# Attention of a transformer block, reordered: denominators into a bank of the scores, the second norm's root inside a tile, one slot of projection weights

## The chip, the core and the metric

One NeuronCore of a Trainium2 chip runs the whole kernel. Its engines have queues of their own and meet at semaphores: PE multiplies matrices (PEld are its weight loads), DVE, ACT and POOL work on vectors, SP issues DMAs. The metric is device time in microseconds (us) of one launch, lower is better. A difference of 0.5%, some 8 us here, is about what a measurement of this kernel can tell from no change.

## The reference

A block on x of shape 8 x 1024 x 256, float32. Two layer norms, each scaled and shifted by values made from a conditioning vector; a causal linear attention of 16 heads of 16 channels; and a feed-forward part with 32 routed experts and a shared one. The part that the change touches, per batch row:

```python
h = layernorm(x) * (1 + ca) + sa
q, k, v = split_heads(h @ W_qkv.T)
q, k = (elu(q) + 1) * D ** -0.5, elu(k) + 1
num = causal(q @ k.T) @ v             # as a scan over chunks with a state S
den = causal(q @ k.T).sum(-1)         # as q . running_sum(k)
x = x + ga * ((num / max(den, 1e-6)) @ W_out.T)
h2 = layernorm(x) * (1 + cb) + sb     # goes to DRAM for the experts
logits = h2 @ gate_w                  # choose the expert of each token
```

Then the tokens are ranked by expert, and the shared and the routed experts run.

## The kernel before

The function `attention` walks 8 batch rows of 1024 tokens (here called batches 0 to 7), each in TB = 8 tiles of 128 tokens; two tiles are a pair p. Every engine runs its own copy of the loop nest: `batches` calls `body` for batches 0 and 1, then a hardware loop `Fori` of three rounds with two batches in each, then a last `body` in which only the work that lags behind is left (the tail). No scheduler moves anything: the order of each engine is the order in which its `body` is written.

On PE tile i does this, in order: the scores of the tile (`scores`, four banks `pS4`), a transpose (`x_transpose` of the next pair's normed rows on an even tile, `k_rows` on an odd one), the output projection of tile i-2 (`project`), the key projection on an odd tile (`qk` into `pQ`), the numerators and the state of tile i-1 (`sums`), transposes of the second norm's rows of the batch before (`h2_transpose`, tiles 3 to 6), the query projection and the spread of the denominators on an even tile (`qk`, `spread_denominators`) or the value projection on an odd one (`v`), and router logits (`logits`, tiles 3 to 6). Every float32 product with weights is three matmuls of parts hi and lo, in `mm3` (L85 to L87).

The denominators of a pair need a chain over three engines. PE multiplies `qz` (POOL) by `blocks` (`denominators`, into a piece of bank `pN`), DVE clamps and inverts (`invert`), ACT widens them (`den_wide`), PE transposes that into the first bank of `pS4` (`spread_denominators`), and ACT copies it out (`den_all`). That bank has first to be read by DVE's causal mask (`sc_masked`); the scores of the next tile write it again and wait for `den_out`.

The output of a tile goes from DVE (`o`) to ACT (`o_hi`) to DVE (`o_lo`) to PE (`project`), and back to DVE, which adds it to `X1` and takes the moments of the second norm (`mean2`). Once per batch, in tile 2, DVE makes the root of all moments of the batch before (`rsqrt`, 12 small linked instructions, and `shift2`). After that ACT norms a pair per tile (`norm2`), POOL scales, shifts and stores it, PE transposes it and makes logits, DVE fetches them (`LG`). In batches 0 and 1 DVE also takes the first norm's `moments` of later batches, three row blocks per tile.

The projection weights are multiplied by the batch's `ga`, and split in `wo_hi` and `wo_lo`, once per batch in tile 0; there are two slots of them, which is why the loop has two batches in a round.

## Time and profile before

| | us |
|---|---|
| median of 3 runs (1604.77 to 1612.58) | 1606.84 |
| the profiled execution | 1613.77 |
| its span, first to last instruction | 1612.2 |
| attention, first scores to the end of the tail | 41.9 to 741.0 |
| the tail alone | 701.1 to 741.0 |

The profiled execution lies 6.9 us above the median of the runs and 1.6 us above its own span. Attention is 43% of the span; what follows starts when its last logits have been fetched. In a profile a matmul row lasts until its modelled end, so that rows of PE overlap, and an idle time in brackets is what the engine stood still ahead of a row, with the instruction that ended it.

### The profile page before, as it was taken

Reading aid. Unit: us, or ns where it says so; the run is one execution under the profiler, and the core shown is the slowest. Engines: PE = TensorE matmul, PEld = TensorE weight load, DVE = VectorE, ACT = ScalarE, POOL = GpSimd, SP = SyncE. Lnnn points to the kernel's source line nnn. Section 1 sums busy time; section 2 is a strip of 40 time slices with the busy share of each in tenths; the row PEclk is TensorE's granted clock in tenths of the full one; section 3 lists DMA queues with packets and bytes.
Section 4 is the critical chain, followed back from the end, with each engine's and each line's share of the span. In section 5 each row is a group of like instructions: output and inputs, shape, how many; then the busy total and the mean of one; then the engine's idle time right before and its main releaser. Section 6 shows DMA issues by size and latency. Waiting matters only on the chain. (4 is left out here: it accounts for less than half of the span.)

```text
span 1612.2 us, 31674 instructions
## 1 busy us (share of the span) xinstructions
PE 1357.6 (84%) x10036; PEld 1150.1 (71%) x10037; DVE 758.4 (47%) x1467; ACT 645.9 (40%) x1149; POOL 837.2 (52%) x632
## 2 busy tenths in 40 slices
PE   4888888988898888852798959988999889978997
PEld 2767767777787777751577848877878778757886
DVE  3676666565656565645577622211212112114666
ACT  2464555565656555632232213322323223222332
POOL 2444546474647465643036766456654654605664
PEclk8798898999899989975799979999999999998998
DMA  6600200101010201002224443444443444413543
GB/s 202 211 2 8 79 2 24 64 33 57 21 67 22 68 21 67 21 27 78 79 85 160 156 166 125 169 143 132 167 166 123 166 157 143 157 44 110 164 138 108
DMA packets 94678, 158.42 MB, mean 98 GB/s; under 512 B 7512, under 2 KB 72536, under 8 KB 94304
## 3 DMA queue, kind: packets, MB, share of 16 engines
q1 hardware_dynamic: 59872, 99.70, 18.4%
q0 software_dynamic: 11008, 33.57, 6.4%
q10 hardware_dynamic: 23680, 23.60, 4.5%
q8 instruction: 72, 1.18, 0.3%
q14 instruction: 46, 0.38, 0.1%
HBM read 103.85 MB, written 52.99 MB: 97 GB/s over the span
## 5 line engine op out<-in xcount | busy, mean ns | idle before, releaser
L1459 POOL TENSOR_TENSOR w_hi<-raw,nought 128x1024 fp32r<-128x1024 f32 x64 | 121.2, 1894 | 184.7 <-DMA raw<-in_rw 172.0
L1596 DVE TENSOR_TENSOR r_prod<-r_U,r_act_g 128x512 f32<-128x512 f32 x84 | 58.1, 692 | 271.5 <-ACT r_act_g L1558 264.1
L1515 PE MATMUL r_D<-w_down,aT 128*128 x672 | 159.2, 380 | 1.6 <-ACT r_ys L1572 1.6
L672 POOL TENSOR_SCALAR q_even_odd<-qT,parity 128x512 f32<-128x512 f32 x66 | 106.5, 1624 | 93.8 <-DVE qT L752 93.2
L1461 POOL TENSOR_TENSOR w_lo<-raw,w_hi 128x1024 fp32r<-128x1024 f32 x64 | 151.8, 2371 | 5.0
L1558 ACT ACTIVATE r_act_g<-r_G 128x512 f32<-128x512 f32 x84 | 50.2, 597 | 252.2 <-PE r_U L87 252.2
L695 POOL TENSOR_SCALAR_AFFINE_SELECT A<-A 128x1536 f32<-128x1536 f32 x64 | 101.1, 1580 | 83.1 <-ACT A L629 82.9
L1515 PEld LDWEIGHTS r_D<-w_down,aT 128*128 128x128 f32 x672 | 121.2, 190 | 15.2 <-issue 2.2
L1074 POOL DMA_INDIRECT slot_rows<-s_to_scale,s_where x64 | 71.8, 1122 | 86.3 <-DVE s_where L1225 68.4
L85 PE MATMUL r_G<-w_hi,x_lo 128*128 x168 | 77.0, 459 | 36.9 <-POOL w_lo L1461 30.7
L441 PE MATMUL pS<-q_even_odd,kT 32*128 32x256 f32 x1024 | 76.0, 411 | 29.2 <-ACT den_all L649 22.5
L1590 DVE TENSOR_TENSOR x_lo<-r_X,x_hi 128x256 fp32r<-128x256 f32 x84 | 35.7, 425 | 129.4 <-ACT x_hi L1549 129.3
L629 ACT ACTIVATE A<-pS 128x1536 f32<-128x1536 f32 x64 | 92.3, 1442 | 0.0
L1108 POOL DMA_INDIRECT s_got<-slot_results,s_where x64 | 69.0, 1078 | 43.5 <-POOL s_where L1105 43.5
L1170 ACT ACTIVATE s_act_g<-s_pG 128x512 f32<-128x512 f32 x64 | 38.3, 599 | 132.4 <-PE s_pU L87 132.4
L85 PE MATMUL pQ<-h_hi,wq_lo 128*128 128x256 f32 x264 | 82.9, 314 | 9.2 <-DVE h_lo L738 6.3
L85 PE MATMUL pO<-wo_hi,o_lo 128*128 128x256 f32 x128 | 44.4, 347 | 51.2 <-DVE o_lo L778 29.6
L85 PE MATMUL s_pY<-sw_hi,s_a_lo 128*128 128x256 f32 x256 | 74.9, 293 | 14.8 <-DVE s_gated L1211 11.3
L711 POOL TENSOR_TENSOR h2s<-xn,sc 128x512 f32<-128x512 f32 x32 | 41.5, 1298 | 78.6 <-ACT xn L582 78.6
L86 PE MATMUL pQ<-h_lo,wq_hi 128*128 128x256 f32 x264 | 78.5, 297 | 0.0
L490 PE MATMUL pN<-A,v_pad 128*32 128x128 f32 x2048 | 78.3, 300 | 0.0
L87 PE MATMUL pQ<-h_hi,wq_hi 128*128 128x256 f32 x264 | 78.2, 296 | 0.0
(214 smaller groups left out, 3975.1 us busy)
## 6 DMA issues: line engine op xcount, KB each, us to landing
raw<-in_rw SPq DMA_DIRECT2D x64, 512.0 KB, 5.4
w_down<-in_rw SPq DMA_DIRECT2D x32, 512.0 KB, 3.7
slot_rows<-X SPq DMA_DIRECT2D x24, 512.0 KB, 5.7
r_rows<-slot_rows ACTq DMA_DIRECT2D x44, 256.0 KB, 2.9
slot_results<-r_ys ACTq DMA_DIRECT2D x42, 256.0 KB, 2.9
X<-in_x SPq DMA_DIRECT2D x8, 1024.0 KB, 12.5
h_rows<-h POOLq DMA_DIRECT2D x32, 256.0 KB, 2.6
s_rows<-h_rows SPq DMA_DIRECT2D x16, 512.0 KB, 4.5
```

The source lines that it names most:

```text
L85: pe.matmul(out, lhs[1], rhs[0], start=start, stop=False, **kw)
L86: pe.matmul(out, lhs[0], rhs[1], start=False, stop=False, **kw)
L87: return pe.matmul(out, lhs[0], rhs[0], start=False, stop=stop, **kw)
L441: mm = pe.matmul(pS4[:, j, c * 2 * P:(c + 1) * 2 * P].rearrange("p (h l) -> p h l", h=2), kT[p % 2][r, c, l], q_even_odd[p % 2][r, c, :, l ...
L490: mm = pe.matmul(pN[32 * j:32 * j + 32, 0, c, :], v32, A[i % 2][:, j, c * 2 + eo, :], start=i % TB == 0 and c == 0 and eo == 0, stop=True, ...
L629: act.activation(A[i % 2][:, 1:4, :, :].rearrange("p n h l -> p n (h l)"), pS4[:, 1:4, :], ACT.Copy).then_inc(s["sc_copied"], 1)
L672: ins = pool.tensor_scalar(q_even_odd[p % 2][:, :, h, :], qT[p % 2][:, :, :], parity[:, h:h + 1], None, ALU.mult)
L695: pool.affine_select(out=a, in_=a, compare_op=ALU.is_ge, fill=0.0, base=0, pattern=[[0, 12], [1, P]], channel_multiplier=-1).then_inc(s["s ...
L1074: pool.indirect_dma_start(out=xs_d, out_offset=bass.IndirectOffsetOnAxis(ap=where[n][:, t:t + 1], axis=0), in_=to_scale[n][:, t, :], in_of ...
L1459: pool.tensor_tensor(w_hi[:, k, w], raw[k][:, w], nought[:, :].broadcast_to([P, W3]), ALU.add).then_inc(w_lead, 1)
L1461: pool.tensor_tensor(w_lo[:, k, w], raw[k][:, w], w_hi[:, k, w], ALU.subtract).then_inc(w_ready, 1)
L1515: mm = pe.matmul(pD[:, 0:E], aT[k % 2][:, j, :], w_down[:, bass.ds(slot, 1), j * E:(j + 1) * E].rearrange("p a w -> p (a w)"), start=j == ...
```

## The change

1. `denominators` no longer stands inside `sums` but ahead of it, writes into the first bank of `pS4` and waits for the mask of the pair's first tile. `invert` on DVE follows `split` directly. `spread_denominators` on PE stands ahead of the query projection, and ACT copies `den_all` ahead of the query's exponent and relu.
2. On DVE `o` of a tile stands ahead of the state `S`, and on odd tiles both stand ahead of the running sum of k (`sum_k`), which was ahead of them.
3. The root of the second norm moves from ahead of the mask of tile 2 to the end of tile 2, ahead of `q_sum`. It reads `mean2_kept`, a new copy of the moments. `norm2`, POOL's part, the transposes and the logits each come one tile later. On even tiles `norm2` stands ahead of `den_wide`, on odd tiles ahead of `v_rows`.
4. On ACT the first `norm` of an odd tile stands ahead of `h2T` and `v_rows`.
5. The fetch of the logits (`LG`) stands ahead of `q_sum`; it was the last of a tile.
6. There is one slot of projection weights. `wo_hi` and `wo_lo` are made in tile 1, once the last projection of the batch before is done. The loop has one batch in a round: six rounds, from batch 2 to 7.

The core of the diff. The loop:

```diff
-        body(0, True, False, 0)
-        body(1, False, False, 1)
-        with eng.Fori(1, B // 2) as m:
-            for k in range(2):
-                body(m * 2 + k, False, False, k)
-        body(B, False, True, 0)
+        body(0, True, False)
+        body(1, False, False)
+        with eng.Fori(2, B) as b:
+            body(b, False, False)
+        body(B, False, True)
```

PE:

```diff
-            def denominators(b, p, start=False):
+            def denominators(b, p):
                 wait(pe, "qz_done", pairs(b, p))
-                wait(pe, "den_ok", pairs(b, p - 1))
+                wait(pe, "sc_masked", tiles(b, 2 * p))
...
+                    if i % 2 == 0 and not last:
+                        denominators(b, p)
                     if not behind(1):
-                        sums(b, i - 1, (b, p) if i % 2 == 0 and not last else None)
-                    elif i == 0 and not last:
-                        denominators(b, 0, start=True)
-                    if 3 <= i < 3 + PB and not first:
-                        u = i - 3
+                        sums(b, i - 1)
+                    if 4 <= i and not first:
+                        u = i - 4
...
                         if i % 2 == 0:
+                            spread_denominators(b, p)
                             qk(b, p + 1, 0, "q_done", ("h32_done", pairs(b, p + 1)))
-                            spread_denominators(b, p)
```

ACT, where the weights and the norm of an odd tile are made:

```diff
-                        if i == 0:
+                        if i == 1:
                             wait(act, "wo_scaled", b + 1)
-                            wait(act, "pr_done", tiles(b - 2, TB - 1))
-                            act.activation(wo_hi[slot][:, :, :], wo_gated[:, :, :], ACT.Copy).then_inc(s["wo_led"], 1)
+                            wait(act, "pr_done", tiles(b - 1, TB - 1))
+                            act.activation(wo_hi[:, :, :], wo_gated[:, :, :], ACT.Copy).then_inc(s["wo_led"], 1)
+                    if 3 <= i < 3 + PB and i % 2 == 0 and not first:
+                        norm2(b - 1, i - 3)
```

DVE:

```diff
-                    if i == 2 and not first:
-                        wait(dve, "mv2", tiles(b - 1, TB - 1))
-                        wait(dve, "xn2_done", pairs(b - 2, PB - 1, 2))
-                        rsqrt(dve, rstd2[:, :], mean2[:, :, 1], work2[:, :], bits2[:, :], s["newton2"], (b - 1) * NEWTON_OPS)
-                        dve.scalar_tensor_tensor(shift2[:, :], mean2[:, :, 0], -1.0, rstd2[:, :], ALU.mult, ALU.mult).then_inc(s["norm2_ready"], 1)
...
                         if i % 2 == 0:
                             split(b, p + 1)
+                            invert(b, p)
+                    if i == 2 and not first:
+                        wait(dve, "mv2", tiles(b - 1, TB - 1))
+                        dve.tensor_copy(mean2_kept[:, :, :], mean2[:, :, :]).then_inc(s["mean2_kept"], 1)
...
                         k_sum(b, p + 1, i)
-                        sum_k(b, p + 1)
...
+                    if i % 2 and not last:
+                        sum_k(b, p + 1)
+                    if i == 2 and not first:
+                        wait(dve, "mean2_kept", b)
+                        wait(dve, "xn2_done", pairs(b - 2, PB - 1, 2))
+                        rsqrt(dve, rstd2[:, :], mean2_kept[:, :, 1], work2[:, :], bits2[:, :], s["newton2"], (b - 1) * NEWTON_OPS)
+                        dve.scalar_tensor_tensor(shift2[:, :], mean2_kept[:, :, 0], -1.0, rstd2[:, :], ALU.mult, ALU.mult).then_inc(s["norm2_ready"], 1)
+                    if 4 <= i and not first:
+                        u = i - 4
+                        wait(dve, "lg_done", pairs(b - 1, u))
+                        dve.tensor_copy(LG[:, bass.ds((b - 1) * TB + 2 * u, 2), :], pO[:, 0:2 * X].rearrange("p (t x) -> p t x", t=2)).then_inc(s["lg_out"], 1)
                     if i % 2 == 0 and not last:
                         q_sum(b, p + 1, i)
```

Three places show the order that results. The first is PE in an even tile without logits. Before, from the projection on (`L459` are the denominators, `L479`, `L490` and `L497` are `sums`; the twelve rows of the query projection, L85 to L87, follow, and then `L468`, the spread):

```order
L87 MATMUL pO<-wo_hi,o_hi 128x256
L479 MATMUL pN<-qT,S 128x128 x2
L459 MATMUL pN<-blocks,qz 128x8 x4
L490 MATMUL pN<-A,v_pad 32x128 x16
L497 MATMUL pSt<-v_pad,krow 128x128 x2
L85 MATMUL pQ<-h_hi,wq_lo 128x256
```

And with the change (`L461` the denominators, `L469` the spread):

```order
L87 MATMUL pO<-wo_hi,o_hi 128x256
L461 MATMUL pS<-blocks,qz 128x8 x4
L480 MATMUL pN<-qT,S 128x128 x2
L489 MATMUL pN<-A,v_pad 32x128 x16
L496 MATMUL pSt<-v_pad,krow 128x128 x2
L469 MATMUL pS<-ident,den_wide 128x128 x4
L85 MATMUL pQ<-h_hi,wq_lo 128x256
```

The denominators moved ahead of all of `sums`, the spread ahead of the query projection, which now is the last of the tile.

The second is DVE from an odd tile's key (`kT`) into the even tile behind it, in batch 0 (there `stats` and `mean` are the first norm's moments). Before:

```order
L744 SCALAR_TENSOR_TENSOR kT<-ek,rk 128x512
L759 COPY k_carry<-k_sums 128x2
L762 SCALAR_TENSOR_TENSOR k_sums<-kT,k_carry,zero_row 128x256 x2
L809 TENSOR_TENSOR S<-pSt,blocks 128x256
L816 TENSOR_TENSOR o<-pN,den_all 128x256
L175 BN_STATS stats<-X 128x6 x3
L178 BN_AGGR mean<-stats 128x2 x3
L778 TENSOR_TENSOR o_lo<-o,o_hi 128x256
```

And with the change:

```order
L745 SCALAR_TENSOR_TENSOR kT<-ek,rk 128x512
L810 TENSOR_TENSOR o<-pN,den_all 128x256
L812 TENSOR_TENSOR S<-pSt,blocks 128x256
L760 COPY k_carry<-k_sums 128x2
L763 SCALAR_TENSOR_TENSOR k_sums<-kT,k_carry,zero_row 128x256 x2
L175 BN_STATS stats<-X 128x6 x3
L178 BN_AGGR mean<-stats 128x2 x3
L779 TENSOR_TENSOR o_lo<-o,o_hi 128x256
```

`o` and `S` moved ahead of the carry and the two scans; the next tile's `o_lo` now stands behind the scans.

The third is ACT in an even tile with a pair of the second norm (`xn` here is `norm2`'s). Before, from the copy of the scores to the next tile's `o_hi`:

```order
L629 ACTIVATE A<-pS 128x1536
L639 ACTIVATE h2T<-pO 128x512
L644 ACTIVATE den_wide<-den_rec 128x512
L602 ACTIVATE eq<-pQ 128x512
L603 ACTIVATE rq<-pQ 128x512
L649 ACTIVATE den_all<-pS 128x512
L582 ACTIVATE xn<-X,shift,rstd 128x256 x2
L619 ACTIVATE o_hi<-o 128x256
```

And with the change:

```order
L626 ACTIVATE A<-pS 128x1536
L579 ACTIVATE xn<-X,shift,rstd 128x256 x2
L640 ACTIVATE den_wide<-den_rec 128x512
L645 ACTIVATE h2T<-pO 128x512
L652 ACTIVATE den_all<-pS 128x512
L599 ACTIVATE eq<-pQ 128x512
L600 ACTIVATE rq<-pQ 128x512
L616 ACTIVATE o_hi<-o 128x256
```

`norm2` moved from the tile's end to ahead of `den_wide`, and the query's `eq` and `rq` moved to the end, where the next tile's `o_hi` stands right behind them.

## Rows read from the trace of the kernel before

**Rows 1.** Batches 1, 4, 7: us, busy us of each engine (instructions), PE clock, DMA.

```profile
115.10:207.40 92.30, 75.06 (x765) 66.17 (x765) 63.23 (x166) 48.13 (x81) 47.08 (x35) 0.87 0.12 38
377.00:461.20 84.20, 74.39 (x764) 65.53 (x764) 48.69 (x104) 46.47 (x78) 44.63 (x33) 0.88 0.13 42
...
625.00:701.10 76.10, 65.52 (x765) 57.26 (x764) 48.02 (x106) 47.87 (x81) 46.87 (x35) 1.00 0.06 19
```

**Rows 2.** The same for tiles 0, 2, 4, 6, 7 of batch 7.

```profile
624.96:634.78 9.82, 7.78 (x91) 6.45 (x91) 4.93 (x13) 7.63 (x14) 5.11 (x4) 1.00 0.01 3
...
641.96:652.53 10.57, 7.93 (x91) 6.51 (x91) 7.53 (x27) 7.08 (x13) 3.19 (x2) 1.00 0.01 2
...
662.26:672.46 10.20, 8.81 (x103) 7.84 (x103) 6.11 (x15) 7.89 (x15) 7.05 (x6) 1.00 0.08 28
...
682.23:693.45 11.22, 8.80 (x103) 7.82 (x103) 7.50 (x15) 7.90 (x15) 6.40 (x6) 1.00 0.17 48
693.45:701.10 7.65, 7.57 (x90) 6.61 (x90) 4.63 (x12) 3.20 (x5) 5.04 (x4) 1.00 0.01 2
```

**Rows 3.** Timeline, batch 3, tiles 0 and 1: start, duration, instruction, [idle before].

```profile
299.14 0.66 PE L401 MATMUL pQ<-ident,xn 128*128 128x128 f32 x4 [0.59 <-ACT xn L572]
...
300.10 0.38 PE L85 MATMUL pO<-wo_hi,o_lo 128*128 128x256 f32 x1 [0.30 <-DVE o_lo L778]
...
305.71 0.65 PE L468 MATMUL pS<-ident,den_wide 128*128 128x128 f32 x4 [0.31 <-ACT den_wide L644]
305.97 0.59 ACT L603 ACTIVATE rq<-pQ 128x512 f32<-128x512 f32 x1
...
306.59 0.69 DVE L752 SCALAR_TENSOR_TENSOR qT<-eq,rq 128x512 f32<-128x512 f32 x1 [1.39 <-ACT rq L603]
...
307.22 1.15 PE L441 MATMUL pS<-q_even_odd,kT 32*128 32x256 f32 x16 [0.86 <-ACT den_all L649]
...
308.71 0.36 PE L85 MATMUL pO<-wo_hi,o_lo 128*128 128x256 f32 x1
```

**Rows 4.** Timeline, end of that tile 1: key, scans, next scores, `qz`.

```profile
312.56 0.69 DVE L744 SCALAR_TENSOR_TENSOR kT<-ek,rk 128x512 f32<-128x512 f32 x1 [1.41 <-ACT rk L603]
...
313.49 1.39 DVE L762 TENSOR_TENSOR_SCAN k_sums<-kT,k_carry,zero_row 128x256 f32<-128x256 f32 x2
...
314.41 1.15 PE L441 MATMUL pS<-q_even_odd,kT 32*128 32x256 f32 x16
...
314.80 0.40 DVE L809 TENSOR_TENSOR S<-pSt,blocks 128x256 f32<-128x256 f32 x1
314.97 1.28 POOL L678 TENSOR_TENSOR qz<-qT,k_sums 128x512 f32<-128x512 f32 x1 [2.31 <-DVE k_sums L762]
```

**Rows 5.** Timeline, tile 2 of batch 3: first and last of the root's 13.

```profile
316.77 0.17 DVE L65 TENSOR_SCALAR work<-mean 128x8 f32<-128x8 f32 x1
...
319.19 0.17 DVE L783 SCALAR_TENSOR_TENSOR shift<-mean,rstd 128x8 f32<-128x8 f32 x1
```

**Rows 6.** PE's loop branches, attention and shared part: ns min/median/max.

```profile
L362 PEldq COMPARE_BRANCH  x3: 83/4852/4889, 371.6 to 699.1; - x3
...
L1021 PEldq COMPARE_BRANCH  x2: 83/160/237, 891.3 to 932.0; - x2
```

**Rows 7.** Busy time from branch to branch: attention, shared.

```profile
371.58:535.38 163.80, 140.06 (x1529) 122.88 (x1530) 97.04 (x209) 95.91 (x162) 93.82 (x68) 0.94 0.13 44
891.27:931.99 40.72, 37.51 (x210) 32.46 (x209) 25.48 (x35) 11.79 (x18) 30.61 (x31) 0.96 0.48 155
```

**Rows 8.** Timeline: PE's first scores behind the loop's branch.

```profile
376.96 1.15 PE L441 MATMUL pS<-q_even_odd,kT 32*128 32x256 f32 x16 [3.37 <-issue]
```

**Rows 9.** Timeline, batch 0: the first norm's moments in a tile.

```profile
98.39 1.07 DVE L175 BATCH_NORM_STATS2 stats<-X 128x6 f32<-128x256 f32 x3
```

**Rows 10.** Timeline, tail: a pair's norm, and POOL waiting for it.

```profile
718.75 1.08 ACT L582 ACTIVATE xn<-X,shift,rstd 128x256 f32<-128x256 f32 x2
...
719.93 1.25 POOL L711 TENSOR_TENSOR h2s<-xn,sc 128x512 f32<-128x512 f32 x1 [1.79 <-ACT xn L582]
```

More of the change, by code:

```diff
@@ L152, in attention @@
     wo_raw, wo_gated = sb("wo_raw", [P, EC, E]), sb("wo_gated", [P, EC, E])
-    wo_hi, wo_lo = [sb(f"wo_hi{n}", [P, EC, E], F32R) for n in range(2)], [sb(f"wo_lo{n}", [P, EC, E], F32R) for n in range(2)]
+    wo_hi, wo_lo = sb("wo_hi", [P, EC, E], F32R), sb("wo_lo", [P, EC, E], F32R)
     gate = sb("gate", [P, EC, X])
@@ L372, in _, with body @@
             zero = X1[:, NT:NT + 4, :]
-            def body(b, first, last, slot):
+            def body(b, first, last):
                 if not first:
@@ L515, in logits, with body @@
                 mm.then_inc(s["lg_done"], 1)
-            def body(b, first, last, slot):
+            def body(b, first, last):
                 for i in range(TB):
@@ L610, in v_rows, with body @@
                                pQ[:, :].rearrange("p (j e d) -> p j e d", j=2 * HP, e=2), ACT.Copy).then_inc(s["v_out"], 1)
-            def body(b, first, last, slot):
+            def body(b, first, last):
                 for i in range(TB):
@@ L645, in body @@
                                            ACT.Copy).then_inc(s["den_widened"], 1)
-                            elu_parts(b, p + 1, "q_done", eq, rq, ("q_el", pairs(b, p)), "q_parts")
+                    if 4 <= i and not first:
+                        wait(act, "ht_done", pairs(b - 1, i - 4))
+                        wait(act, "lg_done", pairs(b - 1, i - 5))
+                        act.activation(h2T[:, :, :, :].rearrange("p t c l -> p (t c l)"), pO[:, :], ACT.Copy).then_inc(s["h2T_out"], 1)
+                    if 3 <= i < 3 + PB and i % 2 and not first:
+                        norm2(b - 1, i - 3)
+                    if not last:
+                        if i % 2 == 0:
                             wait(act, "den_spread", pairs(b, p))
@@ L649, in body @@
                             act.activation(den_all[p % 2][:, :, :, :].rearrange("p t c l -> p (t c l)"), pS4[:, 0, :], ACT.Copy).then_inc(s["den_out"], 1)
+                            elu_parts(b, p + 1, "q_done", eq, rq, ("q_el", pairs(b, p)), "q_parts")
                         else:
                             v_rows(b, p + 1, i)
-                            norm(b, p + 2)
-                    if 2 <= i < 2 + PB and not first:
-                        norm2(b - 1, i - 2)
             norm(0, 0)
@@ L678, in q_times_sums, with body @@
                 pool.tensor_tensor(qz[p % 2][:, :, :], qT[p % 2][:, :, :], k_sums[:, :, :], ALU.mult).then_inc(s["qz_done"], 1)
-            def body(b, first, last, slot):
+            def body(b, first, last):
                 for i in range(TB):
@@ L691, in body @@
                             spread_q(b, p + 1, tiles(b, i - 2))
+                        if i == 1:
+                            wait(pool, "wo_led", b + 1)
+                            wait(pool, "pr_done", tiles(b - 1, TB - 1))
+                            apart(pool, noted, b)
+                            pool.tensor_tensor(wo_lo[:, :, :], wo_gated[:, :, :], wo_hi[:, :, :], ALU.subtract).then_inc(s["wo_ready"], 1)
                         wait(pool, "sc_copied", tiles(b, i))
@@ L770, in invert, with body @@
                 dve.reciprocal(den_rec[:, :, :], den[:, :, :]).then_inc(s["den_inv"], 1)
-            def body(b, first, last, slot):
+            def body(b, first, last):
                 for i in range(TB):
@@ L828, in body @@
                             first_norm(dve, lo, lo + 3 * TB + 4 * b, (2 + b) * NEWTON_OPS)
-                    if 3 <= i < 3 + PB and not first:
-                        u = i - 3
-                        wait(dve, "lg_done", pairs(b - 1, u))
-                        dve.tensor_copy(LG[:, bass.ds((b - 1) * TB + 2 * u, 2), :], pO[:, 0:2 * X].rearrange("p (t x) -> p t x", t=2)).then_inc(s["lg_out"], 1)
             split(0, 0)
```

60 lines of the change are left out of this document (23 added, 37 removed).

## Prediction

> **What bounds the kernel now.** I read the busy time by batch first, then by tile, then the timeline of two tiles. The attention part runs alone, and the next part starts on its last logits, so what it gains or loses the kernel gains or loses. In batch 7 PE is busy 65.5 of 76.1 us, DVE 48.0, ACT 47.9, POOL 46.9 [rows 1]. So PE sets the pace, and the 10.6 us in which it stands still are what another order can win in a batch. The reader is to see two more things in [rows 1]. Batch 7 had PE's clock at 1.00 throughout; batch 4, the same work, had 0.88 and took 84.2 us. Of the two levels, 1.2 and 2.4 GHz, 0.88 means 0.12 x 2 x 84.2 = 20.2 us at the lower, and these cost 84.2 - 76.1 = 8.1 us: 0.40 us per us. Batch 1 (0.87, 24 us at the lower level) took 92.3; batches 2 and 6 read like 1 and 4, batches 3 and 5 like 7. That makes about 88 us at 1.2 GHz, worth some 35 us.
>
> By tile [rows 2] the idle time is busy against length: 2.0 us in tile 0, 2.6 in tile 2, 1.4 in tile 4, 2.4 in tile 6, nothing in tiles 1 (7.2 us, between the rows of 0 and 2) and 7, some 0.9 in tiles 3 and 5 (9.7 and 9.8 us). An even tile is where PE waits: in tile 0 for the next pair's normed rows 0.59, for `o_lo` 0.30, for `den_wide` 0.31 and, ahead of the next scores, for `den_all` 0.86 [rows 3], together 2.06 us.
>
> **The change, part by part: the plain even tile.** `norm` ahead of `v_rows` makes the normed rows early: 0.59 goes. The query projection now lies between the spread and the next scores, so `den_all` (one copy on ACT, about as long as the 0.59 of `rq`) is done under it: 0.86 goes. The spread's wait for `den_wide` 0.31 may stay or go; the chain in front of it starts earlier, but ACT still copies the scores first. What is new: DVE runs the scans behind `o` and `S`. After the key (ends 313.25 in [rows 4]) come `o` and `S`, 0.40 each, the carry, 0.2 with its wait, and both scans, 1.39: to 315.65, which is 1.25 after the next scores began (314.41). Then `o_lo` 0.43, and PE can project at 1.8, where it could at 1.5 (307.22 to 308.71 in [rows 3]): a wait of 0.3 as before. `qz` lasts 1.28 from the same scans, so the denominators start 2.6 after the scores, just behind the projection. I take 9.82 - 2.06 + 0.4 = 8.1 us.
>
> **The plain odd tile** pays. The query's `rq` ended 0.66 ahead of these scores (306.56 against 307.22); now the projection is the tile's last work on PE, and two ACT passes of 0.59 end some 1.3 behind the scores' start. `q_sum` (0.69) and `o_lo` (0.43) stand behind them on DVE, so the projection starts at 2.6 instead of 1.5: 7.2 + 1.1 = 8.3 us. The pair: 16.4 against 17.0.
>
> **Tiles 2 and 3.** The root, 13 instructions from 316.77 to 319.36, 2.6 us [rows 5], leaves its place ahead of the mask, so tile 2 becomes a plain even tile: 8.1 instead of 10.6. At the tile's end it has `q_sum` behind it, which waits for `rq` anyway; the root ends some 0.9 later than that, and POOL's spreading of q and PE's next projection wait with it: 7.2 + 1.1 + 0.9 = 9.2 for tile 3, which also loses its logits work (9.7 before). The copy to `mean2_kept` is a small DVE instruction like those of the root, 0.2, with no one behind it but the residual sum.
>
> **Tiles 4 to 7.** `norm2` ahead of `den_wide` on an even tile puts a pair's norm, 1.08 [rows 10], into the chain of denominators; PE has the second norm's transposes ahead of the spread, and I leave it 0.7 of waiting, plus the 0.3 of `o_lo`: 8.8 busy + 1.0 = 9.8 for tiles 4 and 6 (10.2 and 11.2 before). Tile 5 keeps 0.25 of waiting: its logits lie behind the query projection, which gives `rq` its time: 9.05 (9.8 before). Tile 7 takes over one set of transposes and logits, 8.8 - 7.57 = 1.2, and 0.25: 9.1 (7.65 before).
>
> The eight: 8.1 + 8.3 + 8.1 + 9.2 + 9.8 + 9.05 + 9.8 + 9.1 = 71.4 against 76.1. **-4.7 us per batch, -28 for batches 2 to 7.** Bounds: nothing, where POOL's work on the same data holds DVE up; -9, where almost all of the 10.6 goes.
>
> **Batches 0 and 1** carry moments, 1.4 us per tile: 1.07 for the statistics [rows 9], 0.3 for their aggregation. They stood behind `o`; now they stand behind the scans on odd tiles and behind `q_sum` on even ones, each time ahead of an `o_lo` that PE already waits for. Added to the tiles above that is about 2.5 a pair: some +6 net of the gain in batch 0, where all tiles are plain; in batch 1 the 92.3 less 0.40 x 24 is 82.7 at the upper clock, against 71.4 + 10: -2. **+4** (0 to +12).
>
> **The loop.** PE's branch back to the loop's head took 4.85 and 4.89 us, and the one that falls through 0.08 [rows 6]; PE's queue covers a part, and 3.37 us of standing still are left [rows 8]. Two rounds' ends are taken now, five then: 3 x 3.4 = **+10**. One round has 1529 matmuls and 1530 weight loads now [rows 7], half of it then. The shared part's round of 210 and 209 branches in 0.24 [rows 6, 7]. So the cost of a body of some 1530 lies between 0.2 and 4.9; I take the upper end, as its length is four times the cheap one's and half of the dear one's. The Trainium skill speaks against the change here: "Runtime: NRT & Kernel Launch", section Instruction fetch mechanics, says that a taken branch whose target is outside the fetched window stalls for a fetch, and prefers unrolling; this trace agrees with 4.85 against 0.24. The same section gives PE room for 2048 instructions; by that figure, as an estimate, a body of 1530 would still be held and the branches be cheap, the first rival below.
>
> **The weights.** `wo_hi` moves into tile 1 of ACT, between the copy of the scores and the key's exponent, which waits for PE there; `wo_lo` stands ahead of POOL's select, whose result is wanted a tile later. Nothing; were that cover gone, a split of one copy and one POOL pass, 2 us per batch. The earlier fetch of `LG` stands ahead of `q_sum`, which waits for `rq` about as long: nothing.
>
> **The clock.** Less waiting inside tiles favours the higher level, more gaps at rounds' ends the lower. Batch 4, which follows such a gap, fell; batch 7, which does not, did not. The gap's own fall must stay. Bounds: 17 us at 1.2 GHz, one fall of 3.4 (as long as the gap) per round's end, or batch 4's 20.2 in each of six batches and 24 in batch 1, 145 us; at 0.40 that is 7 and 58 us against 35 now. I take 70 us, nearer to today's 88: **-7**.
>
> **The tail.** `norm2` of the odd pairs no longer stands behind `h2T`, where POOL waited 1.79 [rows 10]: two of three steps win that, the copy costs 0.2: **-3**.
>
> Sum: -28 + 4 + 10 - 7 - 3 = -24, so 1613.8 - 24 = 1590 for an execution like the profiled one. That lies 6.9 above the median of the runs, so **1583**.
>
> **The rivals.** (1) *Rounds' ends are cheap.* A body half as long is still at hand: five branches cost 0.2 each, the two gaps of now go as well, and the falls behind them. -17 and some -8 more: 1558. For it: the short loops' 0.24. Against: 1530 is no short loop. (2) *The clock, and slower.* Each batch from 3 on now follows a gap, as 4 and 6 did, which fell and took 8.1 more each, while 3, 5 and 7 followed none and never fell. If the gap brings these falls with it, the clock's share is +23 instead of -7, the sum +6, and with an order gain of 3 a batch +16: 1623. It decides once a batch loses more to the clock than the 4.7 that its order wins. For it: that pattern; against: 4 and 6 repeat each other almost to the tenth, which makes them one piece of evidence, and batches 1 and 2 lost as much with no gap ahead of them. (3) *The order gives nothing*: the odd tile's new wait eats the even tile's gain, as it nearly does in the plain pair, and the kernel stays at 1607 or so.
>
> **How the numbers follow.** The forecast 0.44, rival 1 0.18, rival 2 0.22, rival 3 0.16. More than 0.5% faster is below 1598.8: most of the forecast (0.40), rival 1, and 0.05 of the rest: 0.63. Slower, over 1614.9: three quarters of rival 2 and 0.02: 0.19. Within 0.5%: 0.18. The range takes in rival 1 with a further 10 us and rival 2's centre: 1548 to 1623; the forecast's own is 1568 to 1600.
>
> **What would show it.** A batch without falls near 71 us between first scores, and 3.4 more where a branch lies; tile 2 near tile 0; the scores of odd tiles without a wait for `den_all`; a projection in odd tiles that waits about 1 us for `o_lo`; five PE branches of about 4.9 us; batch 0 some 6 us longer. It would be wrong if the branches are short, if the clock falls in every batch, or if DVE ops stretch beside POOL.

## The result, and the profile after

| | before | after |
|---|---|---|
| median, 4 runs each, us | 1609.71 (1604.77 to 1615.11) | 1546.35 (1537.90 to 1551.21) |
| the profiled execution | 1613.77 | 1551.21 |
| attention, first scores to its end | 41.9 to 741.0 | 40.5 to 676.9 |

The change makes the kernel faster: 0.960 of before, 95% interval 0.954 to 0.966. The forecast was 1583; 1546.35 lies 1.7 us below the range. All of the gain is in and ahead of attention: in the profiled executions attention is 62.7 us shorter and starts 1.4 sooner, while what follows takes 1.6 longer. Ratios here and below leave out executions more than 1.5% above the fastest of the same kernel (three of the ten of `before_root_late` among them), and medians are of all.

Busy time by stretch, batches 0 to 7 and then the tail, as in [rows 1] (us, PE, PEld, DVE, ACT, POOL busy with instructions, PE's clock, DMA):

```profile
40.49:119.64 79.15, 64.52 (x666) 55.55 (x665) 48.83 (x146) 41.79 (x67) 31.87 (x22) 0.87 0.30 102
119.64:202.56 82.92, 69.24 (x765) 60.85 (x764) 56.68 (x166) 49.18 (x83) 46.74 (x35) 0.94 0.13 43
202.56:280.60 78.04, 70.61 (x766) 61.14 (x765) 52.70 (x124) 48.48 (x82) 45.53 (x34) 0.93 0.12 41
280.60:352.05 71.45, 65.80 (x765) 57.05 (x764) 49.17 (x106) 48.50 (x82) 46.60 (x34) 1.00 0.14 48
352.05:425.56 73.51, 69.02 (x766) 59.88 (x765) 48.86 (x106) 48.51 (x82) 46.59 (x34) 0.95 0.14 46
425.56:498.44 72.88, 66.99 (x766) 58.55 (x765) 49.16 (x106) 48.41 (x82) 47.21 (x34) 0.98 0.13 46
498.44:570.37 71.93, 67.41 (x766) 58.24 (x765) 49.32 (x106) 48.49 (x82) 46.60 (x34) 0.98 0.14 47
570.37:642.40 72.03, 67.51 (x765) 58.32 (x764) 49.18 (x106) 48.57 (x82) 46.59 (x34) 0.98 0.07 23
642.40:676.90 34.50, 16.07 (x100) 13.34 (x100) 7.78 (x33) 6.96 (x14) 15.44 (x17) 0.64 0.12 37
```

Batch 3 ran at the upper clock throughout and took 71.45 us; batch 7 of before, at the same clock, took 76.1 [rows 1]. The clock column also shows a second gain: share below 1.00, times 2, times the length gives 10.0 + 10.9 + 0 + 7.4 + 2.9 + 2.9 + 2.9 = 37 us at 1.2 GHz in batches 1 to 7, where before had about 88.

The tiles of batch 3, which answer [rows 2]:

```profile
280.60:288.71 8.11, 7.49 (x92) 6.45 (x91) 5.28 (x12) 4.46 (x7) 4.24 (x3) 1.00 0.13 43
288.71:296.44 7.73, 7.15 (x89) 6.09 (x88) 4.52 (x10) 5.90 (x10) 5.58 (x4) 1.00 0.00 0
296.44:305.26 8.82, 7.73 (x93) 6.52 (x92) 7.33 (x16) 5.12 (x8) 3.64 (x3) 1.00 0.00 0
305.26:314.52 9.26, 7.60 (x93) 6.55 (x92) 6.84 (x23) 6.37 (x11) 4.61 (x3) 1.00 0.00 0
...
333.69:343.08 9.39, 9.13 (x105) 7.81 (x104) 5.67 (x12) 6.62 (x12) 7.94 (x7) 1.00 0.08 28
343.08:352.05 8.97, 8.82 (x103) 7.90 (x102) 6.73 (x12) 5.98 (x11) 6.26 (x5) 1.00 0.75 256
```

PE's loop branch, for [rows 6] (ns, least, median, most), and one round from branch to branch, for [rows 7]:

```profile
L363 PEldq COMPARE_BRANCH  x6: 76/208/232, 279.2 to 641.0; - x6
```

```profile
279.23:350.68 71.45, 65.80 (x767) 57.05 (x766) 49.17 (x107) 48.51 (x81) 46.60 (x34) 1.00 0.14 48
```

With 767 matmuls and 766 weight loads in a round a taken branch costs 0.2 us, not 4.9. The first scores of a round, where [rows 8] has 3.37 us of standing still, have no idle time ahead of them now. PE in tiles 0 to 2 of batch 3, for [rows 3] (start, duration, instruction, idle before it and what ended that):

```profile
282.95 0.38 PE L85 MATMUL pO<-wo_hi,o_lo 128*128 128x256 f32 x1 [0.62 <-DVE o_lo L779]
...
286.75 0.60 PE L469 MATMUL pS<-ident,den_wide 128*128 128x128 f32 x4
...
288.71 1.15 PE L441 MATMUL pS<-q_even_odd,kT 32*128 32x256 f32 x16
...
291.06 0.36 PE L85 MATMUL pO<-wo_hi,o_lo 128*128 128x256 f32 x1 [0.39 <-issue]
...
299.02 0.36 PE L85 MATMUL pO<-wo_hi,o_lo 128*128 128x256 f32 x1 [0.86 <-issue]
```

The waits for `den_wide` (0.31) and `den_all` (0.86) of [rows 3] are gone; what is left is the projection's wait for `o_lo`, 0.4 to 0.9 us in each of these tiles. (An idle time marked `issue` ends with no instruction that the profile names; `o_lo` ends 0.1 us ahead of both.)

In the tail POOL waits for a norm between two pairs once, as in [rows 10], and not between the others, and the tail is 34.5 us instead of 39.9:

```profile
663.04 1.26 POOL L712 TENSOR_TENSOR h2s<-xn,sc 128x512 f32<-128x512 f32 x1 [2.20 <-ACT xn L579]
```

### The profile page after: what moved, and what is told of

Same layout as the page of the kernel before. It is cut to its first block and busy times, and to the rows that moved or that the text cites. A ratio compares the mean times of both kernels' runs of the same rounds, so it can differ in the third digit from the quotient of the medians.

```text
span 1549.7 us, 31761 instructions
## 1 busy us (share of the span) xinstructions
PE 1341.1 (87%) x10035; PEld 1134.1 (73%) x10037; DVE 755.2 (49%) x1475; ACT 650.1 (42%) x1149; POOL 836.7 (54%) x632
## 5 line engine op out<-in xcount | busy, mean ns | idle before, releaser
L673 POOL TENSOR_SCALAR q_even_odd<-qT,parity 128x512 f32<-128x512 f32 x66 | 102.6, 1567 | 121.2 <-DVE qT L753 120.7
L85 PE MATMUL r_G<-w_hi,x_lo 128*128 x168 | 76.8, 457 | 34.9 <-POOL w_lo L1463 32.1
L85 PE MATMUL s_pY<-sw_hi,s_a_lo 128*128 128x256 f32 x256 | 75.5, 295 | 15.5 <-DVE s_gated L1213 12.0
L679 POOL TENSOR_TENSOR qz<-qT,k_sums 128x512 f32<-128x512 f32 x33 | 42.9, 1300 | 80.1 <-DVE k_sums L763 80.1
L85 PE MATMUL pO<-wo_hi,o_lo 128*128 128x256 f32 x128 | 41.7, 326 | 50.4 <-issue 39.8
L85 PE MATMUL pQ<-h_hi,wq_lo 128*128 128x256 f32 x264 | 81.0, 307 | 4.5 <-DVE h_lo L739 2.5
L87 PE MATMUL pQ<-h_hi,wq_hi 128*128 128x256 f32 x264 | 77.9, 295 | 0.0
L1177 ACT ACTIVATE s_a_hi<-s_prod 128x512 fp32r<-128x512 f32 x64 | 40.5, 632 | 83.8 <-DVE s_prod L1200 82.1
```

The lines of the kernel that those rows point to most:

```text
L85: pe.matmul(out, lhs[1], rhs[0], start=start, stop=False, **kw)
L87: return pe.matmul(out, lhs[0], rhs[0], start=False, stop=stop, **kw)
L673: ins = pool.tensor_scalar(q_even_odd[p % 2][:, :, h, :], qT[p % 2][:, :, :], parity[:, h:h + 1], None, ALU.mult)
```

## The experiments

All were timed beside runs of the kernel before, and the ratio is to these. The two padded kernels ran once each.

| run | what it is | median, us | ratio (95%) |
|---|---|---|---|
| two_batch_rounds | after, rounds of two batches | 1563.23 | 0.976 (0.969 to 0.982) |
| before_one_batch_rounds | before with part 6 alone | 1632.54 | 1.017 (1.010 to 1.024) |
| round_of_1959, round_of_2211 | after, padded matmuls | 1824.48, 2021.21 | one run each |
| before_one_slot | before, weights of part 6 | 1644.38 | 1.021 (1.017 to 1.024) |
| spread_late | after, spread back | 1540.04 | 0.956 (0.952 to 0.959) |
| root_first | after, root back | 1588.91 | 0.986 (0.983 to 0.990) |
| sums_first | after, part 2 undone | 1559.49 | 0.971 (0.965 to 0.977) |
| two_slots | after, part 6 undone | 1554.06 | 0.966 (0.960 to 0.972) |
| root_late | before_one_batch_rounds, root moved | 1627.70 | 1.014 (1.008 to 1.021) |
| before_root_late | before, root moved | 1615.71 | 1.002 (0.997 to 1.006) |
| second_norm_later | root_late and the rest of part 3 | 1564.15 | 0.973 (0.968 to 0.978) |
| before_second_norm_later | before with part 3 alone | 1557.56 | 0.970 (0.965 to 0.975) |
| sooner | after, `o_hi` and `o_lo` sooner | 1538.83 | 0.956 (0.953 to 0.958) |
| late_spread_sooner_o | three steps further | 1539.83 | 0.959 (0.953 to 0.965) |
| late_spread_moments | two steps further | 1528.94 | 0.951 (0.945 to 0.956) |

The theory of the prediction: dear branches, an order that wins 4.7 us a batch, and a clock that hardly moves. The rivals: cheap branches, and a clock that follows the rounds' gaps.

### What a round's end costs

`two_batch_rounds`:

```diff
-        with eng.Fori(2, B) as b:
-            body(b, False, False)
+        with eng.Fori(1, B // 2) as m:
+            for k in range(2):
+                body(m * 2 + k, False, False)
```

> The changed kernel with two batches in a round of the attention loop again (three rounds), all else as changed. Theory (the round's length): PE's branch takes about 4.9 us again at two rounds' ends, PE stands still some 3.4 us there, and the clock falls follow these gaps: batches 4 and 6 are 5 to 8 us longer than 3 and 5; in all +15 to +22 us, ratio to the kernel before 0.97 to 0.975. Rival (the order inside tiles keeps the clock up by itself): the two gaps alone, +7 us, ratio about 0.965, batches 4 and 6 as short as in the changed kernel. Rival (the branch costs nothing to the whole): ratio 0.96, no difference.

PE's branch, and the first scores behind it:

```profile
L363 PEldq COMPARE_BRANCH  x3: 83/5941/6192, 351.6 to 654.6; - x3
```

```profile
358.27 2.09 PE L442 MATMUL pS<-q_even_odd,kT 32*128 32x256 f32 x16 [5.25 <-issue]
```

The dear branch is back, at about 6 us, and 5.25 of it is standing still (5.0 at the other round's end). By the medians the kernel loses 17 us, as the theory said; between the profiled executions it is 12.5, of which the two gaps are 10.2. The falls behind the gaps came out as expected for one of the two only: batch 6 takes 76.5 us instead of 71.9, batch 4 takes 73.1 instead of 73.5. So the round's length makes the branch dear, and the shorter round is worth 12 to 17 us here.

`round_of_1959` has 12 more small matmuls on PE in seven tiles of each batch, into an unread piece of a bank, and `round_of_2211` has 21. Both only lengthen the round:

```diff
+                    for _ in range(12):
+                        pe.matmul(pN[:, 1, 0, 0:HC], ident[:, :], blocks[:, :, 0], start=False, stop=True, skip_group_check=True)
```

> The changed kernel with 84 small extra matmuls per batch on PE, whose result nothing reads, so that a round has about 1959 instructions on PE instead of 1623; it is slower by the extra work, some 20 us a batch at most. Only PE's branch is asked for: by a limit at 2048 instructions it stays at 0.2 us; by a limit near the tested 1623, or one that depends on where the pages lie, it takes 4 to 5 us.

> The same with 147 extra matmuls, about 2211 instructions in a round on PE. By a limit at 2048 instructions PE's branch takes 4 to 5 us; if it stays at 0.2 us the limit lies higher, between 2211 and the 3239 of the kernel before.

The branches of the shorter of the two, and one of its rounds:

```profile
L363 PEldq COMPARE_BRANCH  x6: 79/3388/3704, 369.5 to 914.8; - x6
```

```profile
476.34:585.33 108.99, 102.23 (x935) 91.55 (x934) 46.29 (x106) 48.31 (x81) 46.28 (x34) 0.81 0.10 33
```

The branch is cheap at 767 + 766 matmuls and loads in a round and costs 3.4 us at 935 + 934; with 1058 + 1057 it costs 3.3 to 3.6. So the expectation for the shorter padding, cheap below 2048 instructions, missed, and it goes by a limit between the first two lengths; where the code lies was not varied by itself. (The padding also costs more than expected, 35 us a batch in the shorter kernel.) The Trainium skill, "Runtime: NRT & Kernel Launch", section Instruction fetch mechanics, gives PE room for 2048 instructions; the trace agrees that the changed kernel's round is held, and not that one with some 1,950 records of PE is, if each instruction leaves one. The measurement decides: a round as long as the changed kernel's is held here, one a fifth longer is not.

### Part 6 alone, and its two halves

`before_one_batch_rounds` is the kernel before with one slot of weights, made in tile 1, and one batch in a round.

```diff
-                        if i == 0:
+                        if i == 1:
                             wait(act, "wo_scaled", b + 1)
-                            wait(act, "pr_done", tiles(b - 2, TB - 1))
+                            wait(act, "pr_done", tiles(b - 1, TB - 1))
```

> The kernel before with the loop and the weights of the changed one alone: one batch in a round, one slot of projection weights made in tile 1; the order of all else as before. Theory (the round's length): branches of 0.2 us, no gap of 3.4, and without the gaps batches 4 and 6 stay at the upper clock as 3, 5 and 7 did: 2 x 3.4 + 2 x 8.1 = 23 us less, ratio about 0.985. Rival (the waits inside tiles make the clock fall, the gap has no part in it): 7 us less, ratio 0.995, some batches still with some 20 us at 1.2 GHz.

Both theories missed. The branches are cheap, 0.2 us, and the kernel is slower. Tile 2 of batch 4, and DVE and POOL at its start:

```profile
405.63:418.22 12.59, 9.28 (x92) 7.74 (x92) 9.93 (x29) 7.11 (x13) 3.37 (x3) 0.86 0.00 0
```

```profile
404.80 1.40 DVE L757 COPY k_carry<-k_sums 128x2 f32<-128x2 f32 x1
```

```profile
402.95 1.27 POOL L694 TENSOR_TENSOR wo_lo<-wo_gated,wo_hi 128x512 fp32r<-128x512 f32 x1 [0.91 <-ACT wo_hi L631]
404.18 2.00 POOL L698 TENSOR_SCALAR_AFFINE_SELECT A<-A 128x1536 f32<-128x1536 f32 x1
```

`wo_lo` pushes POOL's select 1.3 us back. DVE's copy of two columns starts beside it and ends with it (404.80 + 1.40 = 406.20 against 404.18 + 2.00 = 406.18); the scans, `o`, `o_lo` and the root stand behind it, and tile 2 takes 12.6 us. The Trainium skill, "SBUF — State Buffer", section SBUF: two separate sides, says that GpSimd and a VectorE instruction that works in a two-port mode, which it gives for an fp32 copy within SBUF, lock a shared port pair against each other for a whole instruction; these rows agree.

`before_one_slot` keeps the rounds of two batches and changes the weights alone.

> The order of before and its rounds of two batches, with one slot of weights: wo_hi and wo_lo in tile 1, as in before_one_batch_rounds, and nothing else. It parts the two things that run changed at once. If the weights' place costs by itself and the long rounds cost their dear branches besides (three times 4.9 us), the two add: 1632.5 + 14.6 = 1647 us, 1.02 to 1.03 of before, and tile 2 lasts 12.6 us in every batch. Rival: the weights' place costs nothing and it was the rounds of one batch that brought the added falls of the clock; then this is before itself, 0.995 to 1.005, tile 2 10.6 us.

It came out as the sum said: the weights' place costs 33 us in the order of before. Against `before_one_batch_rounds` the shorter rounds give back 12 us by the medians and 6 by the ratios, whose intervals overlap. `two_slots` does the opposite on the changed kernel: two slots, tile 0, rounds of two batches.

> The changed kernel with its sixth part undone: two slots of weights, wo_hi and wo_lo in tile 0, two batches in a round. Against two_batch_rounds (1563.2 us), which has the same rounds and one slot. If one slot costs here what it cost in the order of before (33 us), this is 1530 us and the two effects of part 6 cancel or more; if the place is free in this order, as I had priced it, 1555 to 1570 us; and the wait of the changed order in tile 2 (tile 2 at 8.8 to 12.0 us, where the clock falls) goes in the first case and stays in the second.

Tile 2 of its batch 4, and DVE's copy of two columns in it:

```profile
373.74:382.13 8.39, 7.74 (x92) 6.53 (x91) 6.53 (x23) 5.03 (x8) 2.92 (x2) 1.00 0.01 3
```

```profile
373.90 0.15 DVE L761 COPY k_carry<-k_sums 128x2 f32<-128x2 f32 x1
```

It came out between the two cases, at the edge of the second: 1554, some 9 us below `two_batch_rounds`, though the two intervals overlap. Tile 2 is 8.4 instead of 8.8 without and 10.4 to 12.0 with a fall, so one slot seems to cost something in this order too, a quarter of its price in the old one. Part 6 as a whole, which the prediction put at +10 us, wins some 8 here (1554 to 1546), at the edge of what can be told.

### Which part of the order wins

`spread_late` puts the spread behind the query projection again, and `den_all` behind `rq`.

```diff
-                            spread_denominators(b, p)
                             qk(b, p + 1, 0, "q_done", ("h32_done", pairs(b, p + 1)))
+                            spread_denominators(b, p)
```

> The changed kernel with the spreading of the denominators behind the query projection on TensorE and den_all behind elu of the queries on ScalarE, as before the change. If this part of the order carries the shorter even tiles, each even tile gets 0.9 to 1.2 us longer: 32 tiles, +29 to +38 us, 1575 to 1585 us without the clock; if falls of the clock follow the waits inside tiles, some of the 51 us that the change took off the 1.2 GHz stretches come back as well, up to 20 us more (0.98 to 1.0 of before). Rival: the place is free because the wait only moves to another point of the tile: within 0.5% of the changed kernel, 1540 to 1555 us.

Batch 3, and the scores of its tile 1:

```profile
278.11:349.96 71.85, 65.50 (x766) 57.33 (x765) 47.90 (x106) 48.15 (x82) 47.53 (x34) 1.00 0.14 48
```

```profile
287.34 1.15 PE L441 MATMUL pS<-q_even_odd,kT 32*128 32x256 f32 x16 [1.32 <-ACT den_all L653]
```

The rival holds. Even tiles are longer (tile 0 takes 9.2 instead of 8.1), odd ones shorter by nearly as much (tile 1 takes 7.2 instead of 7.7), as `rq` ends 8.6 us behind the pair's start instead of 9.3. The batch takes 71.85 instead of 71.45, and the clock does not fall in batches 3 to 7. The new place of the spread and of `den_all` is worth nothing that can be told; the place of `denominators`, the rest of part 1, was not undone alone.

`sums_first` undoes part 2: `sum_k` right behind the key, `S` ahead of `o`.

> The changed kernel with DVE's running sum of k right behind the key again, ahead of o and S, and S ahead of o, as before the change. The scans (1.39 us) then delay o, and with it o_hi, o_lo and the next projection in even tiles, while qz and the denominators come sooner. I priced the new place at 0.3 us of waiting in an even tile, so undoing it alone should cost or win little: 1535 to 1555 us. Rival: late sums were what freed the projection: up to 1 us in each even tile, 1555 to 1580 us.

Some 13 us are lost, at the edge of what the intervals tell. That is the rival's figure, near its lower end, but not its mechanism: plain tile 0 gets shorter with early sums, 7.7 us instead of 8.1. The loss sits in tile 2, which takes 11.2 or 12.8 us in each of batches 2 to 7, always with a fall of the clock; in the changed kernel it is 8.8 without and 10.4 to 12.0 with one. In batch 3, DVE ahead of tile 2 and PE in it:

```profile
300.49 1.40 DVE L760 COPY k_carry<-k_sums 128x2 f32<-128x2 f32 x1
```

```profile
305.05 0.36 PE L85 MATMUL pO<-wo_hi,o_lo 128*128 128x256 f32 x1 [2.18 <-issue]
```

The copy stands beside the POOL select that `wo_lo` pushes back. With early sums `o` is behind the copy, and the projection waits 2.18 us instead of 0.86. So late sums win by taking `o` out from behind a copy that one slot of weights makes dear; no run shows what they are worth with two slots.

`root_first` puts the copy and the root ahead of the mask of tile 2 again.

```diff
+                    if i == 2 and not first:
+                        ...
+                        rsqrt(dve, rstd2[:, :], mean2_kept[:, :, 1], work2[:, :], bits2[:, :], s["newton2"], (b - 1) * NEWTON_OPS)
                     if not last:
                         wait(dve, "sc_done", tiles(b, i))
```

> The changed kernel with the root of the second norm (copy, 12 links, shift) ahead of the mask of scores in tile 2 again. 2.6 to 3.8 us of VectorE stand in front of the mask there; if they sit on the chain of the tile, tile 2 is 2 to 3 us longer in seven batches, +14 to +21 us, 1560 to 1567 us, and if falls of the clock follow such a wait, each batch has one of 3.4 us or more in tile 2 or just behind it, +3 us a batch at most: up to 1588 us. Rival: TensorE has work enough in tile 2 to cover it: within 0.5% of the changed kernel.

Tile 2 of batch 4, and PE in it:

```profile
388.66:405.44 16.78, 11.05 (x91) 9.46 (x90) 10.65 (x27) 5.12 (x8) 3.64 (x3) 0.69 0.00 0
```

```profile
391.25 0.36 PE L85 MATMUL pO<-wo_hi,o_lo 128*128 128x256 f32 x1 [0.85 <-issue]
397.07 1.87 PE L461 MATMUL pS<-blocks,qz 128*128 128x8 f32 x8 [4.88 <-DVE A L790]
```

It costs 42 us, the upper end of the theory with falls of the clock. `denominators` now waits for the mask, which stands behind the root: 4.88 us of waiting, in which the clock falls (0.31 x 2 x 16.78 = 10.4 us at 1.2 GHz). In the old order the denominators did not wait for the mask, PE had a part of the sums ahead of them, and the root had no copy in front of it; that the same root cost less there for these reasons is read from the code, not shown by a run.

`root_late` and `before_root_late` do that one move alone on two older kernels.

> before_one_batch_rounds (the order of before, one slot of weights, one batch in a round: 1632.5 us) with one thing more: the root of the second norm at the end of tile 2, with the copy of the moments, as in the changed kernel. Of the change it lacks the places of the denominators, the spread, den_all, the sums, norm, norm2 and the logits. If the root's place is what the order won (its undoing cost 42 us in the changed kernel), this is some 42 to 60 us faster, 1573 to 1590 us, tile 2 at 9.8 to 10.5 us instead of 12.6, and most of the falls of the clock go. Rival: the gain needs the other places as well; then 1610 to 1630 us.

> The kernel before, untouched but for the root at the end of tile 2 with the copy of the moments. If the root alone carries the gain: tile 2 loses 1.0 to 2.6 us in seven batches, and the falls of batches 1, 2, 4 and 6 (88 us at 1.2 GHz, 35 us) mostly go: 1560 to 1580 us, 0.97 to 0.985. Rival: those falls belong to the dear branches of the rounds of two batches and to the moments, and only the 7 x 1.0 to 2.6 us are won: 1588 to 1600 us.

`root_late` came out at the rival's figure, `before_root_late` above both of its own: the move wins nothing that can be told from no change. ACT and PE at the start of tile 3 of `before_root_late`:

```profile
399.55 1.09 ACT L583 ACTIVATE xn<-X,shift,rstd 128x256 f32 x2 [1.16 <-DVE shift L822]
400.56 0.40 ACT L620 ACTIVATE o_hi<-o 128x256 fp32r<-128x256 f32 x1
```

```profile
402.56 0.36 PE L85 MATMUL pO<-wo_hi,o_lo 128*128 128x256 f32 x1 [2.28 <-issue]
```

`norm2`, at the end of tile 2, waits for the late root with `o_hi` behind it, and PE's projection waits 2.28 us in tile 3. The wait has only moved. So `norm2` has to move as well: `second_norm_later` and `before_second_norm_later` take all of part 3 and the earlier fetch of `LG`, and nothing of parts 1, 2 and 4.

```diff
+                    if 3 <= i < 3 + PB and i % 2 == 0 and not first:
+                        norm2(b - 1, i - 3)
...
-                    if 2 <= i < 2 + PB and not first:
-                        norm2(b - 1, i - 2)
```

> root_late (1627.7 us) with the rest of the second norm a tile later too: norm2 (ahead of den_wide or v_rows instead of at the tile's end), POOL's part, the transposes, the logits and their fetch ahead of q_sum. Denominators, spread, den_all, sums and norm stay as before. root_late lost in tile 3 (12.4 instead of 9.8 us), where ScalarE stood at norm2 for the root with the next tile's o_hi and scores behind it. If the second norm's part is worth its gain only as a whole, this is 1565 to 1590 us, tiles 2 and 3 at 9.6 to 10.8 and 7.7 to 10 us, few falls of the clock. Rival: the order needs the places of the sums and denominators too: 1605 to 1630 us.

> The same part (the whole second norm a tile later) done alone on the kernel before, with two slots of weights in tile 0 and rounds of two batches. If the part carries the gain: 1540 to 1575 us, that is as fast as the changed kernel or nearly, since it keeps the weights' older place. Rival: the falls of the clock stay, and it ends at 1590 to 1610 us.

The second came out as the theory said, the first 1 us below the theory's range: on the kernel before, part 3 with the earlier fetch gives 50 us of the 63. Parts 1, 2 and 4 together are the 18 us from `second_norm_later` to the changed kernel; part 4 was not undone alone. Batches 2 to 4 and 7 of `before_second_norm_later`:

```profile
194.99:273.67 78.68, 69.66 (x765) 61.17 (x764) 50.55 (x123) 48.13 (x82) 44.90 (x33) 0.93 0.12 40
273.67:350.79 77.12, 65.45 (x765) 57.33 (x765) 44.87 (x109) 49.25 (x84) 48.34 (x36) 0.99 0.16 52
350.79:424.10 73.31, 68.00 (x765) 59.41 (x765) 45.31 (x103) 46.87 (x79) 43.50 (x32) 0.96 0.13 44
...
577.59:649.66 72.07, 65.45 (x765) 57.32 (x764) 44.31 (x107) 48.05 (x82) 46.86 (x35) 1.00 0.07 25
```

Batch 7 has no fall and takes 72.1 instead of 76.1: this part is worth 4.0 of the order's 4.65. Batch 4, 20 us at 1.2 GHz in before, is at 0.96, which is 5.9 us. The mechanism shows in tile 6. In the old order (here batch 4 of `before_one_batch_rounds`) ACT has two norms ahead of `o_hi`:

```profile
447.80 1.08 ACT L570 ACTIVATE xn<-X,shift,rstd 128x256 f32 x2
448.78 1.08 ACT L580 ACTIVATE xn<-X,shift,rstd 128x256 f32 x2
449.77 0.40 ACT L617 ACTIVATE o_hi<-o 128x256 fp32r<-128x256 f32 x1
```

```profile
451.77 0.36 PE L85 MATMUL pO<-wo_hi,o_lo 128*128 128x256 f32 x1 [2.03 <-DVE o_lo L776]
```

With part 3, in batch 7 of `before_second_norm_later`, `norm2` stands ahead of `v_rows`, where it hides:

```profile
633.22 0.36 PE L85 MATMUL pO<-wo_hi,o_lo 128*128 128x256 f32 x1 [0.36 <-issue]
```

In `before_one_batch_rounds` the clock falls at 452.3, just behind the wait of 2.03.

### Further

`sooner` moves `o_hi` and `o_lo` to the end of the tile that makes `o`, and the first norm's moments into DVE's idle time.

> Not an undoing but a further step: the changed kernel with the moments of batches 0 and 1 moved into VectorE's idle time (ahead of q_sum in even tiles, of k_sum in odd ones), and o_hi and o_lo of a tile at the end of the tile that made o, instead of at the start of the next. If short waits are what is left, project no longer waits for o_lo (0.6 us in even, 0.9 us in odd tiles of batch 3): up to 8 x 4 x 1.5 = 48 us, of which I expect half since the scans and den now wait later, and batches 0 and 1 lose 4 to 8 us each: 1510 to 1530 us, 0.94 to 0.95 of before. Rival: the next wait in line takes the place of the one removed: 1535 to 1550 us.

The rival held: the projection's waits go, others come, and a later batch takes 71.7 us, as in the changed kernel.

`late_spread_sooner_o` and `late_spread_moments` share the late spread and the moments four to a tile with their root in tile 6; the former has `o_lo` sooner as well.

```diff
+                    if i == TB - 2 and isinstance(b, int) and b < 2:
+                        lo = (2 + 3 * b) * TB
+                        first_norm(dve, lo, lo + 3 * TB + 4 * b, (2 + b) * NEWTON_OPS)
                     if i % 2 == 0 and not last:
                         q_sum(b, p + 1, i)
```

> A further step from the changed kernel, out of three: the spread and den_all late, as in spread_late (no falls of the clock from batch 3 on there); o_hi and o_lo at the end of the tile that made o, as in sooner; and the first norm's moments of batches 0 and 1 four to a tile in tiles 0 to 5, ahead of q_sum or k_sum, with their root in tile 6 ahead of q_sum, where it stood at the end of tile 7 and the next batch's mask waited 6.1 us for it. If each holds: batches 0 and 1 at 72 to 76 us, the others at 70 to 71.5: attention ends at 615 to 635 us instead of 676.9, 1485 to 1505 us, 0.925 to 0.935 of before. Rival: the steps take the same slack twice and what one removes the next brings back: 1525 to 1540 us.

> spread_late (1540 us) with one step more: the first norm's moments of batches 0 and 1 four to a tile in tiles 0 to 5, ahead of q_sum or k_sum, and their root in tile 6 ahead of q_sum instead of at the end of tile 7. o_hi and o_lo keep their place. late_spread_sooner_o had batch 1 at 75.8 and batch 2 at 72.9 us so, but tile 2 of its later batches took 10.4 to 13.4 us. If the moments' root is what batches 1 and 2 pay, and the later batches stay at 71.9 as in spread_late: 85.9 + 78.0 falls to some 76 + 73, 1540 - 15 = 1525 us, 0.945 of before. Rival: the moments cost in the new place what they cost in the old: 1535 to 1545 us.

In the first the rival held: tile 2 of its later batches took 10.4 to 13.4 us. The second nearly met its figure: 1528.94 us, 0.951 of before against 0.960 for the changed kernel, with intervals that just overlap. Its batches 1 to 3:

```profile
115.73:194.24 78.51, 68.54 (x765) 60.13 (x765) 59.02 (x166) 48.78 (x83) 48.16 (x35) 0.96 0.13 45
194.24:267.03 72.79, 66.82 (x765) 58.47 (x764) 48.36 (x105) 48.10 (x82) 46.63 (x34) 0.98 0.13 44
267.03:338.91 71.88, 65.51 (x765) 57.34 (x764) 47.94 (x106) 48.15 (x82) 47.52 (x34) 1.00 0.14 48
```

The moments' root, 12 links over 24 columns at the end of tile 7, had kept the mask and `o_lo` of batches 1 and 2 waiting; in the changed kernel tile 0 of batch 1 takes 15.9 us, here 9.2.

## Why the prediction was wrong

By its terms, for the profiled executions:

| term | forecast | measured |
|---|---|---|
| order, batches 2 to 7 | -28 | -28 (6 x 4.65) |
| batch 0; batch 1 | +6; -2 | +6; -3.8 (-9.4 with its clock, 14 us x 0.40) |
| loop ends | +10 | -7 |
| clock, batches 1 to 7 | -7 | -20 (51 us x 0.40) |
| tail | -3 | -5.4 |

**The loop is the step that failed first:** "the cost of a body of some 1530 lies between 0.2 and 4.9; I take the upper end, as its length is four times the cheap one's and half of the dear one's". It is 0.2. A limit lies between the two lengths, and the body is on its cheap side; both gaps of now go instead of three coming, 17 us off. The first rival named this and gave 1558; `two_batch_rounds` shows it.

**The clock is the second:** "I take 70 us, nearer to today's 88". It was 37, 13 us off. The second rival's condition, a gap ahead of each batch, did not come, and the gap explains little of the falls that it was to bring: of the 20 us at 1.2 GHz in batches 4 and 6 of before, 3.4 follow the gap, and `before_one_batch_rounds` has no gap and falls in every batch. In the trace of before twelve falls begin in batches 2 to 7. Seven start within 2.5 us of the end of a wait of the projection for `o_lo`, of 1.8 to 3.2 us; three behind the waits for `den_wide` and `den_all` in tile 2, and two behind a round's gap. The wait in tile 6, here in batch 3:

```profile
358.41 0.36 PE L85 MATMUL pO<-wo_hi,o_lo 128*128 128x256 f32 x1 [2.02 <-DVE o_lo L778]
```

With part 3 alone (`before_second_norm_later`) four falls are left in batches 2 to 7: two of the first kind (3.5 us of waiting in tile 0 of batch 2, 1.25 in tile 4 of batch 5), none of the second, and two at a round's end. The prediction had these waits in its rows, as the 2.4 us of tile 6 [rows 2], and priced them only at their own length.

**The order's size held, in part by luck.** The tiles of batch 3 sum to 71.45 against 71.4, while single tiles miss by up to 0.8 either way: 8.1 and 7.7 for the plain pair (8.1 and 8.3), 8.8 and 9.3 for the pair with the root (8.1 and 9.2), 9.3 and 9.9 for tiles 4 and 5 (9.8 and 9.05), 9.4 and 9.0 for tiles 6 and 7 (9.8 and 9.1). The plain pair was to win 0.6 and won 1.2; the pair with the root was to win 3.0 and won 2.2, as tile 2 loses 0.7 to the projection's wait. `spread_late` shows that the spread, which was to take 0.86 out of an even tile, is worth 0.4 in a whole batch. A sign that was named for being wrong also came: DVE instructions stretch beside POOL. In batch 3 `o_lo` takes 1.33 us in tile 0 while POOL makes `qz` (0.42 in tile 1), and the copy to `mean2_kept`, priced at 0.2, takes 1.31 beside the select.

**"The weights: nothing"** was wrong in size: some 9 us here, if the difference to `two_slots` holds, 33 in the order of before. The cover named for `wo_lo`, that POOL's select is wanted a tile later, was right; what was missed is that the select holds up DVE.

**The tail** won 5.4 instead of 3, and -1.4 lies ahead of the first scores. With +1.6 behind attention the terms sum to -58, and -62.6 was measured. A lower price of the falls that are left would fit the rest: batches 4 to 7 have 16 us at 1.2 GHz and take 4.6 us longer than batch 3, which is 0.28 us per us instead of 0.40, and 4 us on the 37.

**Still open:** why a wait brings a fall in one batch and not in the next. The 2.02 us in tile 6 stand in each of batches 3 to 7 of before, and the clock fell in 4 and 6 alone. In `spread_late` PE waits 1.32 us for `den_all` ahead of odd scores, twice a batch, and nothing falls; in the changed kernel 0.85 us ahead of the projection in tile 2 is followed by a fall in batches 2, 4, 6 and 7.

## What to carry to other kernels

Count the matmuls and loads of a loop's body: here a body of 1,530 branches back in 0.2 us and one of 1,870 in 3.4, so a price between two known lengths is a threshold to be placed, not a slope. Price a wait on TensorE at its length and at the fall of the clock that may follow; the cure here was on another engine, ScalarE, where a long job stood ahead of a short one that TensorE needed. A move that works as a whole (root and `norm2` here) can show nothing when half of it is tried (the root alone).

## What the runs showed of the hardware

- A taken branch cost 0.2 us at 1,533 matmuls and loads in a round, 3.4 at 1,869 and at 2,115, 4.9 at 3,059 in the kernel before and 6 in `two_batch_rounds`, whose rounds are as long; of these, 3.37 and 5.25 were standing still.
- A DVE copy of 128x2 took 0.15 us alone (`two_slots`) and 0.84 to 1.40 beside POOL's select, ending with it.
- The same 2 us wait of PE (tile 6 of before) was followed by a fall of the clock in batches 4 and 6 and not in 3, 5 and 7. Length alone does not decide: 0.85 us ahead of a projection was followed by falls, 1.32 us ahead of odd scores was not.
